# Feed-forward output product in three float32r passes with channels on the partitions, in a one-core attention and feed-forward kernel

### What is the reference?

```python
B, S, D, H = 4, 2048, 256, 16          # hidden width 1024, head width 16
xn  = layernorm(x)
Q, K, V = xn @ WQ + bQ, xn @ WK + bK, xn @ WV + bV
A   = softmax(causal(Q @ K.T / 4))     # per head
att = sum over heads of (A @ V) @ WO + 16 * bO
lt  = xn[:, 1:17];  even, odd = lt[:, ::2], lt[:, 1::2]   # rank-one terms, one set per batch
m1  = even[:, :4] x odd[:, :4]   -> [B, 1024, 256]
m2  = even[:, 4:] x odd[:, 4:]   -> [B, 256, 1024]
h   = gelu(xn @ (W1 + scale * m1).T + b1)
y   = h @ (W2 + scale * m2).T + b2
out = x + att + y
```

### Which lines change?

The hidden values of a bank are split into a high float32r part (GpSimd, tile gh) and a low one (VectorE, tile gl), the own output weight likewise (ScalarE e2h, VectorE e2l). The output product becomes three float32r passes for each hidden bank and each half of the output channels, channels on the partitions and 512 tokens as columns, and follows the hidden bank by two banks inside the same loop (`feed`). ScalarE copies the sum out (yT), and TensorE turns it back behind the second hidden bank of the next slot; VectorE then adds it to y. In slot 2 the Q, K and V products come ahead of the feed-forward products, and the first batch's own output weight is made on GpSimd. VectorE takes the statistics of chunk m+2 behind the values of chunk m, no longer ahead of its fourth subtraction. g shrinks from eight banks to two, y and eff2 to one buffer. The order of the maxima units in slots 16 and 17 changes from 24 and 15 units to 20 and 19.

```diff
 LAG = 2
 XT = LAG + 1
 HT = HID // P
-
-
-UNITS_IN = [[1] * HT + [4] * TT, [2, 1] * (HT // 2) + [NA - 36, 0, 0, 0]]
+OUT_LAG = 2
+GB = 3
+
...
-        eff2 = [sb(f"eff2{v}", [P, HT, D]) for v in range(2)]
-        g = sb("g", [P, HT, CH])
-        y = [sb(f"y{u}", [P, TT, D]) for u in range(2)]
+        eff2 = sb("eff2", [P, HT, D])
+        e2h = sb("e2h", [P, HT, D], F32R)
+        e2l = sb("e2l", [P, HT, D], F32R)
+        g = sb("g", [P, 2, CH])
+        gh = sb("gh", [P, GB, CH], F32R)
+        gl = sb("gl", [P, GB, CH], F32R)
+        y = sb("y", [P, TT, D])
+
+        yT = w_sb[:, 0:2].rearrange("p w c n -> p w (c n)")
...
                 def high(m):
+                    if m == 1:
+                        norm(2)
                     if m >= 1:
                         pool.wait_ge(qk_stored, 16 * 4 * m)
                     for k in range(4):
                         pool.wait_ge(qk_out, 4 * m + k + 1)
                         nc.gpsimd.tensor_scalar(parts[:, k, 0], qk32[:, k], 1.0, 0.0, ALU.mult, ALU.add).then_inc(hi_ready, 1)
-                        if k == 0 and 2 <= m + 1 < NCH:
+                        if k == 0 and 3 <= m + 1 < NCH:
                             norm(m + 1)
+
+                def high_hidden(m):
+                    for k in range(HT):
+                        j = HT * m + k
+                        pool.wait_ge(g_ready, j + 1)
+                        if j >= GB:
+                            pool.wait_ge(g_used, j - GB + 1)
+                        nc.gpsimd.tensor_scalar(gh[:, j % GB], g[:, k % 2], 1.0, 0.0, ALU.mult, ALU.add).then_inc(gh_ready, 1)
+
+                def first_own_output():
+
+                    pool.wait_ge(own2_loaded, 16)
+                    pool.wait_ge(even_loaded, 16)
+                    pool.wait_ge(odd_ready, 1)
+                    outer = g[:, 0].rearrange("p (c i w) -> p c i w", c=KD, i=RANKS)
+                    for r in range(HT // KD):
+                        if r >= 1:
+                            pool.wait_ge(own_step, 2 * r)
+                        nc.gpsimd.tensor_tensor(outer, even[:, RANKS:2 * RANKS, r::RANKS].unsqueeze(1).broadcast_to([P, KD, RANKS, D // RANKS]),
+                                                odd[:, :, RANKS:2 * RANKS].unsqueeze(3).broadcast_to([P, KD, RANKS, D // RANKS]), ALU.mult).then_inc(own_step, 1)
+                        pool.wait_ge(own_step, 2 * r + 1)
+                        rows = eff2[:, KD * r:KD * (r + 1)].rearrange("p c (i w) -> p c i w", i=RANKS)
+                        nc.gpsimd.tensor_tensor(rows, outer, rows, ALU.add).then_inc(rows2_ready if r == HT // KD - 1 else own_step, 1)
+
+                def make_mask():
+
+                    pool.wait_ge(xT_ready, NCH)
+                    pool.wait_ge(lt_stored, 16 * B)
+                    nc.gpsimd.memset(shared["mask"][:], 0.0).then_inc(mask_ready, 1)
+                    pool.wait_ge(mask_ready, 1)
+                    nc.gpsimd.affine_select(out=shared["mask"][:, 2 * CH - P:], in_=shared["mask"][:, 2 * CH - P:], compare_op=ALU.is_ge,
+                                            fill=NEG, base=0, pattern=[[-1, P]], channel_multiplier=1).then_inc(mask_ready, 1)
 
                 norm(0)
                 norm(1)
                 for i in SLOTS_ALL:
+                    if 0 < i - LAG:
+                        high_hidden(i - LAG)
+                    if i == NCH - 1:
+                        make_mask()
                     if i < NCH and i % CB == 0:
                         scaled_rows(i // CB)
                     if i < NCH:
                         high(i)
+                    if i == 1:
+                        first_own_output()
+                    if i == LAG:
+                        high_hidden(0)
 
             @block.scalar
...
+                def high_output(b):
+                    act.wait_ge(rows2_ready, b + 1)
+                    if b >= 1:
+                        act.wait_ge(g_used, HT * CB * b)
+                    nc.scalar.activation(e2h[:], eff2[:], ACT.Identity).then_inc(e2h_ready, 1)
+
+                def turned_output(m):
+                    act.wait_ge(g_used, HT * (m + 1))
+                    if m == 0:
+                        act.wait_ge(wl_ready, 1)
+                    else:
+                        act.wait_ge(y_made, 2 * m)
+                    for half in range(2):
+                        nc.scalar.activation(yT[:, half], psVY[half][:].rearrange("p t d -> p (t d)"), ACT.Identity).then_inc(yT_out, 1)
+
                 def gelu(m):
-                    if m >= 1:
-                        act.wait_ge(y_made, 2 * m)
                     for k in range(HT):
-                        act.wait_ge(h_ready, HT * m + k + 1)
-                        nc.scalar.activation(g[:, k], psH[k % 2][:], ACT.Gelu, bias=b1c[:, k:k + 1]).then_inc(g_ready, 1)
-                        if k == 1 and m + LAG < NCH:
+                        j = HT * m + k
+                        act.wait_ge(h_ready, j + 1)
+                        if j >= 2:
+                            act.wait_ge(gl_ready, j - 1)
+                        nc.scalar.activation(g[:, k % 2], psH[k % 2][:], ACT.Gelu, bias=b1c[:, k:k + 1]).then_inc(g_ready, 1)
+                        if k == 1 and LAG < m + LAG < NCH:
                             turned(m + LAG)
 
...
-                    if 0 <= i - LAG:
+                    if 0 < i - LAG:
                         gelu(i - LAG)
+                        turned_output(i - LAG)
                     if i < NCH:
                         out(i)
-                    if 2 <= i + 1 < NCH:
+                    if CB <= i < NCH and i % CB == 1:
+                        high_output(i // CB)
+                    if 2 <= i + 1 < NCH and i != LAG:
                         high_turned(i + 1)
-                    if 0 <= i + 1 - LAG < NCH:
+                    if i + 1 == LAG:
+                        turned(LAG)
+                    if i == LAG:
+
+                        high_output(0)
+                        table(ACT.Gelu)
+                        gelu(0)
+                        turned_output(0)
+                        high_turned(LAG + 1)
+                    if 0 < i + 1 - LAG < NCH and i != LAG:
                         table(ACT.Gelu)
 
...
                             if m > LAG:
-                                pe.wait_ge(y_ready, 2 * (m - 1 - LAG) + half + 1)
+                                pe.wait_ge(yT_out, 2 * (m - LAG) + half + 1)
                             elif m >= 1:
...
-                def hidden(m):
-                    b, u = m // CB, m % XT
-                    for k in range(HT):
-                        if HT * m + k >= 2:
-                            pe.wait_ge(g_ready, HT * m + k - 1)
-                        if m % CB == 0:
-                            pe.wait_ge(eff1_ready, b + 1)
-                        at = slice(k * P, (k + 1) * P)
-                        in_parts(psH[k % 2][:], eh[:, :, at], el[:, :, at], u).then_inc(h_ready, 1)
-                        first_maxima(m + LAG, k)
-
-                def outputs(m):
-                    b = m // CB
-                    pe.wait_ge(g_ready, HT * (m + 1))
-                    if m % CB == 0:
+                def hidden(m, k):
+                    b, u, j = m // CB, m % XT, HT * m + k
+                    if j >= 2:
+                        pe.wait_ge(g_ready, j - 1)
+                    if m % CB == 0 and k == 0:
+                        pe.wait_ge(eff1_ready, b + 1)
+                    at = slice(k * P, (k + 1) * P)
+                    in_parts(psH[k % 2][:], eh[:, :, at], el[:, :, at], u).then_inc(h_ready, 1)
+
+                def outputs(m, k):
+
+                    b, j = m // CB, HT * m + k
+                    if k == 0 and m % CB == 0:
                         pe.wait_ge(eff2_ready, b + 1)
                     for half in range(2):
+                        if k == 0 and m >= 1:
+                            pe.wait_ge(y_ready, 2 * (m - 1) + half + 1)
+                        elif k == 0:
+                            pe.wait_ge(v_out, 2 * LAG + half + 1)
+                        to, at = psVY[half][:].rearrange("p t d -> p (t d)"), slice(half * P, (half + 1) * P)
+                        terms = [(e2h, gh), (e2l, gh), (e2h, gl)]
+                        for i, (w, part) in enumerate(terms):
+                            if i == 0 and half == 0:
+                                pe.wait_ge(gh_ready, j + 1)
+                            if i == 2 and half == 0:
+                                pe.wait_ge(gl_ready, j + 1)
+                            ins = pe.matmul(to, w[:, k, at], part[:, j % GB], start=k == 0 and i == 0, stop=k == HT - 1 and i == len(terms) - 1)
+                    ins.then_inc(g_used, 1)
+
+                def feed(m):
+                    for k in range(HT + OUT_LAG):
+                        if k < HT:
+                            hidden(m, k)
+                            first_maxima(m + LAG, k)
```

(173 more changed lines are left out.)

2 lines of the change are left out of this document (1 added, 1 removed).

### What does the profiler show before the change?

One profiled execution on the slowest core, in us unless ns is written; L12 is line 12 of the kernel. 1 busy time (PEld: TensorE's weight loads), 2 busy tenths in 40 slices (PEclk: granted clock), 3 DMA queues, 4 the chain that ended last, 5 costly groups with the idle time before them and its releaser, 6 DMA issues.

```text
span 2133.6 us, 79972 instructions
## 1 busy us (share of the span) xinstructions
PE 2080.9 (98%) x35069; PEld 1455.8 (68%) x35069; DVE 1633.1 (77%) x3285; ACT 1532.4 (72%) x3125; POOL 483.1 (23%) x1101
## 2 busy tenths in 40 slices
PE   6999999999899999999999999999999999999997
PEld 4888888888555466666667676666767666676743
DVE  6435244443578998999999899999989999998961
ACT  4444444443138688888888888888888888888887
POOL 2101010101012222121332313133231313323120
PEclk9999999999999999999999999999999999999999
DMA  6444474423124222212222222222222222221011
GB/s 208 134 144 134 135 154 154 133 87 100 40 53 85 44 42 47 43 45 58 49 54 53 64 43 64 59 48 54 53 65 43 64 59 48 56 51 45 7 60 41
DMA packets 99987, 155.78 MB, mean 73 GB/s; under 512 B 13176, under 2 KB 79990, under 8 KB 99638
## 3 DMA queue, kind: packets, MB, share of 16 engines
q1 hardware_dynamic: 98822, 149.88, 26.7%
q10 hardware_dynamic: 816, 0.79, 0.1%
HBM read 98.72 MB, written 51.71 MB: 71 GB/s over the span
## 4 chain that ended last, share of the span: by engine, by line
PE 91%; ACT 4%; DVE 3%; issue 1%; DMA 1%; POOL 0%; SPq 0%; DVEq 0%; POOLq 0%; ACTq 0%
PE ring L328 21%; PE sc L1288 21%; PE pv L1318 20%; PE psVY L808 10%; PE psH L739 8%; PE psQK L739 4%; ACT pr L1227 3%; PE psVY L764 2%; DVE ring L341 1%; PE sc L1337 1%; DVE mx L339 1%; PE psT L730 1%; PE psT L328 0%; PE sc L1327 0%; PE psQK L328 0%
## 5 line engine op out<-in xcount | busy, mean ns | idle before, releaser
L1227 ACT ACTIVATE pr<-sc 128x512 f32<-128x512 f32 (+3 forms) x2560 | 1213.4, 538 | 222.2 <-PE sc L1288 199.3
L1288 PE MATMUL sc<-qs,ks 99*32 99x512 bf16 (+3 forms) x10240 | 827.7, 349 | 2.8 <-ACT pr L1227 1.1
L341 DVE CUSTOM_DVE_ANT_0 ring<-ring,mask 128x1024 f32<-128x1024 f32 (+2 forms) x976 | 713.4, 794 | 11.0 <-PE ring L328 7.3
L1318 PE MATMUL pv<-pr,vq 128*17 128x256 f32 (+1 forms) x9216 | 696.7, 367 | 1.4 <-POOL pr L1173 0.4
L328 PE MATMUL ring<-ks,qs 96*32 96x512 bf16 (+3 forms) x9976 | 689.7, 346 | 8.3 <-DVE mx L341 3.9
L339 DVE TENSOR_REDUCE mx<-ring 128x1 f32<-128x1024 f32 x496 | 596.0, 1222 | 90.5 <-PE ring L328 67.8
L1288 PEld LDWEIGHTS sc<-qs,ks 99*32 99x32 bf16 x10240 | 336.5, 95 | 219.9 <-ACT pr L1227 67.0
L328 PEld LDWEIGHTS ring<-ks,qs 96*32 96x32 bf16 x9976 | 321.0, 96 | 162.8 <-DVE mx L341 20.6
L1173 POOL TENSOR_SCALAR_AFFINE_SELECT pr<-pr 128x256 f32<-128x256 f32 x512 | 207.2, 406 | 951.8 <-ACT pr L1227 945.5
L1318 PEld LDWEIGHTS pv<-pr,vq 128*17 128x17 f32 x9216 | 305.6, 97 | 118.4 <-issue 9.7
L696 ACT ACTIVATE g<-psH,b1c 128x512 f32<-128x512 f32 x128 | 88.1, 689 | 238.7 <-PE psH L739 238.7
(11 more groups left out here) (112 smaller groups left out, 1362.0 us busy)
## 6 DMA issues: line engine op xcount, KB each, us to landing
qk_scr<-parts SPq DMA_DIRECT2D x64, 384.0 KB, 3.2
qs<-qk_scr SPq DMA_DIRECT2D x96, 256.0 KB, 4.1
ks<-qk_scr SPq DMA_DIRECT2D x96, 256.0 KB, 4.1
v_scr<-vp SPq DMA_DIRECT2D x64, 136.0 KB, 2.8
vq<-v_scr SPq DMA_DIRECT2D x16, 544.0 KB, 3.7
x_in<-in_x SPq DMA_DIRECT2D x16, 512.0 KB, 4.3
y<-in_x SPq DMA_DIRECT2D x16, 512.0 KB, 4.4
y_scr<-y SPq DMA_DIRECT2D x16, 512.0 KB, 2.9
```

The costliest lines, as they stand in the source:

```text
L341: ins = nc.vector.tensor_tensor_reduce(out=piece, in0=piece, in1=mask[:, MW - keys:MW], scale=1.0, scalar=NEG, op0=ALU.add, op1=ALU.max, a ...
L1227: nc.scalar.activation(pr[h // 2][probs(n, s)][:, h % 2, q0:], sc[i % 3][:, q0:], ACT.Exp).then_inc(sc_done, 1)
L1288: ins = pe.matmul(to[r:r + COLS, q0:], k[:, h, j * P + r:j * P + r + COLS], q[:, h, c * CH + q0:(c + 1) * CH], start=True, stop=True)
L1318: ins = pe.matmul(pv[VROWS * h:VROWS * h + VW, q0:q1], vq[n % 3][:, j, h], pr[h // 2][probs(n, s)][:, h % 2, q0:q1], start=s == FIRST[c] a ...
```

### What were the times without the change?

| | |
|---|---|
| median of 3 | 2135.24 us (2134.99 to 2137.31) |
| the profiled execution's own time | 2135.34 us |
| its span | 2133.6 us |
| busy over the span | TensorE 98%, VectorE 77%, ScalarE 72%, GpSimd 23% |
| 120 to 220 us: TensorE, VectorE, ScalarE, GpSimd | 100.00, 46.83, 46.43, 15.18 us of 100 |
| 536.5 to 575 us: TensorE, VectorE | 34.45, 21.34 us of 38.5 |
| granted clock, 120 to 500 us and 560 to 650 us | 1.00 and 0.96 |

### What did the forecast say?

The prediction took TensorE, busy without a gap from slot 3 to slot 15, to set the time. About 55 us of stalls against 24 us won, with start and end near even, gave 2162 us, range 2120 to 2182.

### What happened to the run time?

Run time went up by 2.8%.

The kernel after takes 2196.57 us (2194.98 to 2197.16, median of 4 runs) against 2135.36 us before: ratio 1.0283, 95% interval 1.027 to 1.0295. The profiled execution has a span of 2195.4 us, 61.8 us more than before.

What follows compares the result with a forecast made beforehand.

Steps and rivals of the forecast that it cites:

- this mechanism: Start of each slot: without the float32 product between, next work reaches TensorE 14 us sooner, before ScalarE and VectorE are ready.
- The cheaper product: Output product on TensorE: 11.2 us of new passes plus 0.9 us turning back replace 14 us, saving 1.7 to 1.9 us a slot.
- The stalls: Third hidden and first output bank: 2.5 us in five plain slots, some 7 us in six with weight work, about 55 us.
- 2135.3 less 24 plus 55: Slots: 24 us won by the cheaper product over 13 slots, about 55 us lost to stalls in eleven slots.
- The start and the end: Start stays within 5 us; in slots 16 and 17 shorter products win some 7 us, the maxima lose as much.
- the later turn and store of the maxima: Slots 16 and 17: claimed to lose as much as the shorter products win there, some 7 us.

Runs made afterwards that it cites:

- e2h: Not a run: the tile that holds the high float32r part of the own output weight, made by ScalarE in the kernel after.
- e2l: Not a run: the tile that holds the low float32r part of the own output weight, made by VectorE in the kernel after.

### Why the direction was right and the time wrong

**The main cause.** The product's place. Before, 14 us of float32 products stood on TensorE between the Q, K and V products of a chunk and the next hidden banks, and needed nothing that ScalarE and VectorE were still making. The change puts the product inside the hidden loop, where it needs fresh Gelu values, their parts and free PSUM banks. So TensorE meets the end of the other engines' chain at the start of each slot and waits there, 2.5 us in a plain slot and 5.4 to 6.7 us in a slot with own-weight work. Behind the long waits it goes on at half clock. Of the 61.8 us that the profiled kernel is longer, 51.1 arise in slots 4 to 14 in this way. Two comparisons show it. With the kernel before left as it was and only its product moved ahead of the Q, K and V products, the time rose from 2135.85 to 2242.35 us. With the new three-pass product, its low hidden part left out in both kernels, put back behind the Q, K and V products and taken one half of the channels after the other, the time fell from 2187.06 to 2126.52 us, 0.5% below the kernel before. The place by itself was not enough there: with both halves at once it gave 2183.62 us, since TensorE then waited 36.8 us for VectorE to empty the second PSUM bank. The forecast named this mechanism; it put its price too low and gave 2162 us, at most 2182, where 2196.57 was measured.

**The cheaper product: right.** The forecast took 14 us a chunk for the old product and 11.2 and 0.9 us for the new passes and the turning back. With the product back in its place and by halves, nine of the eleven slots from 4 to 14 took 32.9 us, against 34.9 before: 2.0 us saved, where the forecast had 1.7 to 1.9 us a slot.

**The stalls: right in place, near in size.** The forecast had 2.5 us for a plain slot and 7 us for each of six slots with weight work, 55 us in all. The trace shows waits of 48.1 us from 122 to 560 us: 1.7 and 0.9 us in a plain slot, and 6.7 or 5.4 us in a slot with weight work. They are at the two operations that were named, the third hidden bank (23.3 us) and the first output bank (18.4 us), and at one that was not, the first hidden bank: 6.4 us, three times, for VectorE's low part of the hidden weight. The forecast had priced that part's 2.48 us in its 7. Without the own weights of batches 1 to 3 the six long slots fell to 37.1 or 37.2 us and the kernel to 2167.03 us.

**The step that failed: the sum had no term for TensorE's clock.** In slots 4 to 14 the kernel lost 51.1 us. It waited 48.1 us and saved about 22 (11 times 2.0), so some 25 us were lost beside the waits. The trace shows 17.2 us of them: behind the waits stand seven stretches of slow passes, one in each of the six long slots and one in slot 4, with 76 passes in all. These start 0.43 us apart, the first of a stretch up to 0.6, in place of 0.233; that is the step from 2.4 to 1.2 GHz. Three lines from behind a wait for VectorE's y sums:

```profile
171.53 0.79 PE L895 MATMUL psVY<-gh,e2h 128*128 128x512 f32 x1 [4.97 <-DVE y L1032]
172.12 0.63 PE L895 MATMUL psVY<-gh,e2l 128*128 128x512 f32 x1
172.55 0.63 PE L895 MATMUL psVY<-gl,e2h 128*128 128x512 f32 x1
```

The granted clock agrees: 0.92 in the six long slots, 0.95 in slot 4, and 1.00 in the four other plain slots, whose waits of 1.7 and 0.9 us left it alone. The 8 us that remain are a difference and not measured by themselves; part of them is that even at full clock the first pass behind a wait takes 0.35 us to the next start (285.58 to 285.93 us). Without the 17.2 us the kernel would stand near 2179 us, inside the range. The sign was in the trace before: behind its one wait of 4.3 us in slot 2 the hidden passes of the kernel before also start 0.43 us apart (44.00 to 44.43 us). The Trainium skill, page "TensorE: Matmul & The Clock Gate", section "What's actually happening", states that "the default state is throttled, and activity releases the throttle". The traces agree for the long waits, with the two levels above and with a mean clock of 0.94 in the kernel that had only the product moved; behind most of the short ones the clock stayed at 1.00.

**The sum itself.** Its terms, 2135.3 less 24 plus 55, make 2166 us and not 2162; nothing accounts for the other 4.

**The start and the end: small misses.** The start, forecast to stay within 5 us, was 4.9 us longer by the end of slot 3. Slots 16 and 17 were forecast to win and lose 7 us; from slot 15 to the first score product the difference is 0.4 us. Not foreseen were 5.4 us behind it. TensorE waits 4.0 us just ahead of the first score product (1.5 before), and the first 19 us of attention run at a mean clock of 0.81 (1.00 before), which by itself can cost up to 3.6 us. That the later turn and store of the maxima cause this wait was not tested.

**The amount of VectorE's added work was not the cause.** Leaving out the 128 subtractions of the low part, 89.4 us of VectorE's time, gave 9.5 us (2187.06 us). Most of them run beside TensorE. What counts is what VectorE still has to do where TensorE waits for it at the start of a slot: the waits for its y sums fell from 18.4 to 13.1 us.

**Open.** The product in its old place with the low part kept, so with sixteen banks of parts in memory, was not tried; so no run shows that a version with the right output beats the kernel before. Leaving out the first batch's weight on GpSimd gained 5.9 us in the median (2190.64 us), but the trace of that kernel, of the longest of four executions, shows only 1.5 us of that by the end of slot 2.

### What carries over to other kernels?

Before an operation of the bounding engine is moved or merged, ask what stands ready behind it: independent work between a producer and the next use of its results is the cover for every chain that runs beside it. Here the kernel with a product cheaper by about 2 us a slot lost, all told, 4.6 us a slot because it was no longer there when it was needed. Put back, and with its low part left out, it ran 0.5% below the kernel before. Price a new wait on TensorE as the wait and the passes at half clock that can stand behind it: here 2 to 3 us behind the waits of 3.3 and 5.0 us, and nothing behind most of those of 1.7 us. When a product changes its layout, look at which PSUM banks it needs first: both halves at once made 36.8 us of waits that one half after the other did not have.

### What did the runs show of the hardware?

A VectorE operation with both inputs in SBUF and a GpSimd tensor_tensor can slow each other down. While GpSimd ran its eight tensor_tensor operations (42.85 to 55.5 us), three of VectorE's 128x512 subtractions in a row took 1.75 or 1.76 us; with GpSimd's operations left out they took 0.68 us. A later one, at 51.02 us, started together with a GpSimd addition. It took 0.68 us, and the addition took 1.81 us, where the last one took 1.28. Timelines of VectorE and GpSimd in the kernel after, and then of VectorE in the one without GpSimd's operations:

```profile
45.02 1.75 DVE L970 TENSOR_TENSOR qk<-qk,parts 128x512 f32<-128x512 f32 x1
...
51.02 0.68 DVE L973 TENSOR_TENSOR parts<-qk,parts 128x512 bf16<-128x512 f32 x1
...
51.02 1.81 POOL L653 TENSOR_TENSOR eff<-g,eff 128x512 f32<-128x512 f32 x1
...
54.30 1.28 POOL L653 TENSOR_TENSOR eff<-g,eff 128x512 f32<-128x512 f32 x1
```

```profile
43.69 0.68 DVE L962 TENSOR_TENSOR qk<-qk,parts 128x512 f32<-128x512 f32 x1
```

The Trainium skill, page "SBUF — State Buffer", section "Who interferes with whom", states that a VectorE instruction with two SBUF inputs contends with a GpSimd instruction that reads SBUF. These rows agree.
